# Two fused attention and feed-forward layers: an early router, a first expert on centred activations, and a longer expert pipeline

**Profile.** How to read it: one execution, slowest core, us unless ns; L and a number is a source line. 1 busy time by engine, 2 the same in 40 slices (tenths; PEclk the granted TensorE clock), 3 DMA queues, 4 the chain that set the end, 5 groups by cost and what they waited for, 6 DMA issues and landing times.

```text
span 121.4 us, 2989 instructions; the slowest of 8 cores (120.5 to 121.4 us)
## 1 busy us (share of the span) xinstructions
PE 107.5 (89%) x1143; PEld 85.1 (70%) x1143; DVE 86.9 (72%) x311; ACT 62.9 (52%) x146; POOL 30.9 (25%) x49
## 2 busy tenths in 40 slices
PE   6899999977999999899999999999796899779920
PEld 1268744643998999899999999864264799656600
DVE  0149999374757546999989773677999988877361
ACT  4106689661597679647575666202979842111200
POOL 4102898972000228950000000020001101115210
PEclk9999999999999999999999999999999855555555
DMA  2899999999999999973673000000000000000001
GB/s 57 101 240 294 328 304 342 313 340 334 340 323 316 330 333 327 338 223 91 174 155 105 3 0 0 0 5 0 0 5 0 0 8 0 5 0 5 0 0 43
DMA packets 5071, 17.55 MB, mean 145 GB/s; under 512 B 705, under 2 KB 1025, under 8 KB 5058
## 3 DMA queue, kind: packets, MB, share of 16 engines
q1 hardware_dynamic: 5058, 17.37, 47.5%
HBM read 17.24 MB, written 0.13 MB: 143 GB/s over the span
## 4 chain that ended last, share of the span: by engine, by line
PE 64%; DVE 19%; issue 9%; POOL 3%; ACT 2%; POOLq 1%; DVEq 0%
PE bank L456 16%; PE bank L474 10%; PE bank L338 9%; DVE mx L1266 4%; PE bank L453 4%; PE bank L589 2%; PE bank L369 2%; PE bank L382 2%; PE bank L700 2%; PE bank L707 1%; PE bank L385 1%; PE bank L602 1%; PE bank L648 1%; PE bank L344 1%; DVE nb L1267 1%
## 5 line engine op out<-in xcount | busy, mean ns | idle before, releaser
L456 PE MATMUL bank<-xn,slots 128*128 128x129 f32 x208 | 25.6, 276 | 0.0
L456 PEld LDWEIGHTS bank<-xn,slots 128*128 128x128 f32 x208 | 24.2, 191 | 0.0
L797 ACT ACTIVATE g<-bank,gb 128x129 f32<-128x129 f32 x32 | 10.0, 365 | 11.5 <-PE bank L456 10.8
L338 PE MATMUL bank<-ones 128*128 128x512 f16 x41 | 14.0, 486 | 2.1 <-POOL mhalf L908 1.2
L474 PE MATMUL bank<-h,slots 128*128 128x129 f32 x104 | 13.6, 278 | 0.4 <-DVE h L1098 0.4
L474 PEld LDWEIGHTS bank<-h,slots 128*128 128x128 f32 x104 | 12.4, 191 | 0.9 <-DVE h L1098 0.9
L1103 DVE SCALAR_TENSOR_TENSOR chain<-stage,chain 128x512 f16<-128x512 f32 x13 | 9.7, 761 | 3.8 <-ACT chain L834 3.8
L1082 DVE TENSOR_SCALAR u<-bank,ub 128x129 f32<-128x129 f32 x32 | 9.6, 344 | 2.6 <-PE bank L456 2.5
L338 PEld LDWEIGHTS bank<-ones 128*128 128x128 f16 x41 | 4.7, 122 | 7.5 <-issue 3.5
L925 POOL TENSOR_TENSOR slots<-slots 128x1536 f16<-128x1536 f32 x3 | 9.3, 3104 | 0.0
L982 POOL TENSOR_TENSOR crstd<-cvar,mhalf 128x1 f32<-128x1 f32 x5 | 2.7, 545 | 25.6 <-DVE cvar L1203 25.6
(11 more groups left out here) (255 smaller groups left out, 211.2 us busy)
## 6 DMA issues: line engine op xcount, KB each, us to landing
slots<-in_experts SPq DMA_DIRECT2D x16, 768.0 KB, 19.1
stage<-in_chain SPq DMA_DIRECT2D x13, 256.0 KB, 4.2
pack<-in_pack SPq DMA_DIRECT2D x1, 604.0 KB, 8.8
late<-in_late SPq DMA_DIRECT2D x1, 256.0 KB
xT<-in_xT SPq DMA_DIRECT2D x1, 129.0 KB, 2.3
wkv<-in_wkv SPq DMA_DIRECT2D x1, 128.0 KB, 3.7
out_x<-slots SPq DMA_DIRECT2D x1, 128.0 KB, 1.7
ctx<-in_ctx SPq DMA_DIRECT2D x1, 96.2 KB, 2.4
```

The costliest lines, as they stand in the source:

```text
L338: pe.matmul(b[:, :], ones16[:, :], ones16[:, :].unsqueeze(1).broadcast_to([P, 4, P]), start=True, stop=True)
L456: mm = pe.matmul(o, w32(e, which, kt, m), xn[:, kt, :], start=(kt == 0), stop=(kt == KT - 1))
L797: act.activation(g[:, e % RING, m, :], bank[e % 2][:, m * TC:(m + 1) * TC], ACT.Relu, scale=-1 / WS if split(e) else -1.0, bias=gb[:, e, m ...
```

**Starting point.**

- time before, median of 2 runs: 124.02 us (123.49 to 124.55)
- profiled execution, its own time: 123.39 us
- span of its slowest core: 121.4 us
- TensorE busy: 107.5 us (89%)
- VectorE busy: 86.9 us (72%)
- ScalarE busy: 62.9 us (52%)
- GpSimd busy: 30.9 us (25%)
- granted TensorE clock, mean of a core: 0.870 to 0.896

**Computes.**

```python
x = x + xattn0(ctx, layernorm(x))            # top-k sparse graph attention
x = x + ffn0(layernorm(x))                   # mixture of 16 experts, the part that is changed
x = x + xattn1(layernorm(x), ctx)            # 16 heads, causal
x = x + ffn1(layernorm(x))                   # four-step chain on the last token, then gates

# ffn0, T tokens, H = D = 256, 16 experts, 4 of them with a weight above zero for each token
logits = x @ router_weight.T + router_bias
top_val, top_idx = top_k(logits, 4)
scores = zeros.at[top_idx].set(softmax(top_val))
gate, up = split(x @ gate_up_proj[e] + gate_up_bias[e])     # each expert e
glu = min(gate, 7) * sigmoid(1.702 * min(gate, 7))
out = sum_e scores[e] * ((clip(up, -7, 7) + 1) * glu @ down_proj[e] + down_bias[e])
```

**Change tried.**

- The router's products are made from the raw `x1` instead of `xn`; a 17th column of 1/D gives each token's mean, and the logits are put right on VectorE afterwards: minus mean times the column sums of the router weights (`rwsum`), times 1/deviation, plus bias.
- The own tokens' variances come as one column, by products with `sq` as the stationary side, instead of as a row spread over all partitions. The warming products between the normalization's steps are gone.
- Expert 0 multiplies the centred activations `cen`; its gate and up results are multiplied by 1/deviation (`rstdb`) on VectorE before they are used. Expert 1 is now an fp32 expert and the split ones are 2, 3 and 4.
- LAG is 4: down products run four experts behind. The fifth buffer of `g`, `u`, `t`, `h` is an older tile that is free by then.
- The chain splits begin at expert 7 instead of 5, 13 chunks as before. The first part of the sum for `x1` is issued ahead of the wait for the second half of `adj`.

```diff
-FIRST_SPLIT = 1
+FIRST_SPLIT = 2
-FIRST_CHUNK = 5
+FIRST_CHUNK = 7
-LAG = 3
+LAG = 4
...
-            return [i for i in range(len(GROUPS)) if 2 + i // 2 == e]
+            return [i for i in range(len(GROUPS)) if 3 + i // 2 == e]
...
             norm_mean(1, x1, TC)
-            norm_squares(1)
-            keep_warm(5, bank[6])
-            pe.wait_ge(ln_vare, 1)
-            keep_warm(3, bank[6])
-            norm_spread(1)
-            keep_warm(2, bank[6])
-
-
-            pe.wait_ge(ln_out, 1)
-            for i in range(2):
-                for kt in range(KT):
-                    mm = pe.matmul(bank[6][:, i * NE:(i + 1) * NE], xn[:, kt, i:i + P], rw[:, kt, :], start=(kt == 0), stop=(kt == KT - 1))
+
+            pe.wait_ge(rwsum_ready, 1)
+            for kt in range(KT):
+                pe.matmul(bank[6][:, 0:2 * (NE + 1)], x1[:, kt, 1:TC], rwx[:, kt, :].unsqueeze(1).broadcast_to([P, 2, NE + 1]),
+                          start=(kt == 0), stop=(kt == KT - 1))
+            for kt in range(KT):
+                mm = pe.matmul(bank[6][0:1, 0:NE + 1], x1[:, kt, 0:1], rwx[:, kt, :], start=(kt == 0), stop=(kt == KT - 1))
             mm.then_inc(logit_mm, 1)
+            pe.wait_ge(ln_sq, 1)
+            for kt in range(KT):
+                mm = pe.matmul(bank[7][:, 0:1], sq[:, kt, 1:TC], onesD[:, 0:1], start=(kt == 0), stop=(kt == KT - 1))
+            mm.then_inc(ln_var, 1)
+            for kt in range(KT):
+                mm = pe.matmul(bank[3][:, 0:1], onesD[:, :], sq[:, kt, 0:1], start=(kt == 0), stop=(kt == KT - 1))
+            mm.then_inc(last_sq, 1)
...
                     pe.wait_ge(in_w[e], 16)
+                    if e:
+                        pe.wait_ge(ln_out, 1)
+                    else:
+                        pe.wait_ge(ln_cen, 1)
+                x = xn if e else cen
                 for which, b, read, done in ((1, bank[2 + e % 2], u_raw, up_mm), (0, bank[e % 2], g_done, gate_mm)):
-                    if e >= 2:
+                    if e == 2:
+
+                        pe.wait_ge(first_read, 2 - which)
+                    elif e >= 2:
 
                         pe.wait_ge(read, 2 * (e - 1))
+                    elif e == 0 and which == 0:
+
+                        norm_spread(1)
...
-            norm_variance(1, x1[:, :, :])
-            norm_last(1, xn[:, :, 0])
+            dve.wait_ge(ln_mean, 1)
+            dve.tensor_tensor(cen[:, :, :], x1[:, :, :], over(bank[5][:, 0:TC]), ALU.subtract).then_inc(ln_cen, 1)
+            dve.tensor_scalar(rneg[:, 1:2], bank[5][:, 0:1], bank[5][:, 0:1], EPS, ALU.mult, ALU.subtract)
+            dve.wait_ge(logit_mm, 1)
+            raw = pairs(bank[6][:, 0:2 * (NE + 1)], 2)
+            link("dve", dve, dve.tensor_scalar(rneg[:, 0:1], raw[:, 1, NE:], raw[:, 1, NE:], EPS, ALU.mult, ALU.subtract))
+            dve.wait_ge(ln_var, 1)
+            dve.scalar_tensor_tensor(vare[:, 0:1], bank[7][:, 0:1], 1.0, rneg[:, 0:1], ALU.mult, ALU.subtract).then_inc(ln_vare, 1)
...
+            dve.tensor_scalar(xn[:, :, 0], cen[:, :, 0], rstd[:, 1:2], None, ALU.mult)
             norm_own(1, xn[:, :, 1:TC], 1).then_inc(ln_out, 1)
...
+            dve.wait_ge(rstdb_ready, 1)
+            dve.wait_ge(up_mm, 1)
+            dve.tensor_tensor(u[0][:, :, :], pairs(bank[2][:, 0:KT * TC]), over(rstdb[:, :]), ALU.mult).then_inc(first_read, 1)
+            dve.wait_ge(gate_mm, 1)
+            dve.tensor_tensor(g[0][:, :, :], pairs(bank[0][:, 0:KT * TC]), over(rstdb[:, :]), ALU.mult).then_inc(first_read, 1)
```

More of the change, by code:

```diff
@@ L48 @@
 PS = 1024.0
-FIRST_CHUNK = 5
+FIRST_CHUNK = 7
 KEYS_AT = FIRST_SPLIT + NSPLIT + 1
-LAG = 3
+LAG = 4
 NSTAGE = 4
 PACK = {"identsel": TC, "othersel": TC, "mask": SEQ, "parity": 2, "hmask2": KT * NH, "headrows": D, "pick": NE, "rbias": NE,
-        "rw": KT * NE, "gub": NE * 4, "bdown": D, "in_gamma": KT, "in_beta": KT, "pn_gamma": KT, "pn_beta": KT,
+        "rw": KT * (NE + 1), "gub": NE * 4, "bdown": D, "in_gamma": KT, "in_beta": KT, "pn_gamma": KT, "pn_beta": KT,
         "d1_b": HT, "agg_b": KT, "d2_b": KT}
@@ L123, in chip_program @@
         gub = const("gub").rearrange("p (e c) -> p e c", e=NE)
-        rw = const("rw").rearrange("p (k e) -> p k e", k=KT)
+        rwx = const("rw").rearrange("p (k e) -> p k e", k=KT)
+        rwsum, rneg = sb("rwsum", [P, NE]), sb("rneg", [P, 2])
         top = sb("top", [P, 2, 8])
@@ L151, in chip_program @@
         RING = LAG + 1
-        g, u, t, h = (sb(n, [P, RING, KT, TC]) for n in "guth")
-        hh = sb("hh", [P, RING, 2, KT, TC], F16)
+        g, u, t, h = ([sb(f"{n}{i}", [P, KT, TC]) for i in range(RING - 1)] + [spare] for n, spare in zip("guth", (xT, res0, x2, sq)))
+        hh = sb("hh", [P, NSPLIT, 2, KT, TC], F16)
+        rstdb = mean0
         kT, k16, q16 = sb("kT", [P, KT, SEQ]), sb("k16", [P, 2, KT, SEQ], F16), sb("q16", [P, 2, KT, P], F16)
@@ L209, in chip_program @@
             "ln_x", "ln_mean", "ln_cen", "ln_sq", "ln_var", "ln_vare", "ln_rstd", "ln_spread", "ln_out"))
+        rwsum_mm, rwsum_ready, last_sq, last_vare, last_rstd0, rstdb_ready, first_read = (sem(n) for n in (
+            "rwsum_mm", "rwsum_ready", "last_sq", "last_vare", "last_rstd0", "rstdb_ready", "first_read"))
         w_scaled, w_lo, xhi_ready, xlo_ready = sem("w_scaled"), sem("w_lo"), sem("xhi_ready"), sem("xlo_ready")
@@ L397, in _ @@
             pe.wait_ge(in_pack, 16)
+            for kt in range(KT):
+                mm = pe.matmul(bank[6][:, 0:NE], onesD[:, :], rwx[:, kt, 0:NE], start=(kt == 0), stop=(kt == KT - 1))
+            mm.then_inc(rwsum_mm, 1)
             def warm_rounds(first, last, n):
@@ L410, in _ @@
             warm_rounds(9, 10, 2)
+            into = [bank[4][:, m * TC:(m + 1) * TC] for m in range(KT)]
+            pe.wait_ge(adj_ready, 1)
+            for m in range(KT):
+                pe.matmul(into[m], adj[:, 0, 1 + m * P:1 + (m + 1) * P], identsel, start=(m == 0), stop=False)
+            pe.matmul(into[0], ident, adj[:, 0, 0:TC], start=False, stop=False)
             pe.wait_ge(adj_ready, 2)
             for m in range(KT):
-                o = bank[4][:, m * TC:(m + 1) * TC]
-                pe.matmul(o, adj[:, 0, 1 + m * P:1 + (m + 1) * P], identsel, start=True, stop=False)
@@ L417, in _ @@
-                pe.matmul(o, adj[:, 1, 1 + m * P:1 + (m + 1) * P], othersel, start=False, stop=False)
-                mm = pe.matmul(o, ident, adj[:, m, 0:TC], start=False, stop=True)
-            mm.then_inc(x1_mm, 1)
-            norm_mean(1, x1, TC)
-            norm_squares(1)
-            keep_warm(5, bank[6])
-            pe.wait_ge(ln_vare, 1)
-            keep_warm(3, bank[6])
-            norm_spread(1)
-            keep_warm(2, bank[6])
-            pe.wait_ge(ln_out, 1)
-            for i in range(2):
-                for kt in range(KT):
-                    mm = pe.matmul(bank[6][:, i * NE:(i + 1) * NE], xn[:, kt, i:i + P], rw[:, kt, :], start=(kt == 0), stop=(kt == KT - 1))
@@ L434, in _ @@
-            mm.then_inc(logit_mm, 1)
+                pe.matmul(into[m], adj[:, 1, 1 + m * P:1 + (m + 1) * P], othersel, start=False, stop=False)
+            pe.matmul(into[1], ident, adj[:, 1, 0:TC], start=False, stop=True).then_inc(x1_mm, 1)
+            norm_mean(1, x1, TC)
+            pe.wait_ge(rwsum_ready, 1)
+            for kt in range(KT):
+                pe.matmul(bank[6][:, 0:2 * (NE + 1)], x1[:, kt, 1:TC], rwx[:, kt, :].unsqueeze(1).broadcast_to([P, 2, NE + 1]),
+                          start=(kt == 0), stop=(kt == KT - 1))
@@ new lines, in _ @@
+            for kt in range(KT):
+                mm = pe.matmul(bank[6][0:1, 0:NE + 1], x1[:, kt, 0:1], rwx[:, kt, :], start=(kt == 0), stop=(kt == KT - 1))
+            mm.then_inc(logit_mm, 1)
+            pe.wait_ge(ln_sq, 1)
+            for kt in range(KT):
+                mm = pe.matmul(bank[7][:, 0:1], sq[:, kt, 1:TC], onesD[:, 0:1], start=(kt == 0), stop=(kt == KT - 1))
+            mm.then_inc(ln_var, 1)
+            for kt in range(KT):
+                mm = pe.matmul(bank[3][:, 0:1], onesD[:, :], sq[:, kt, 0:1], start=(kt == 0), stop=(kt == KT - 1))
@@ L455, in gate_up @@
                             for kt in range(KT):
-                                mm = pe.matmul(o, w32(e, which, kt, m), xn[:, kt, :], start=(kt == 0), stop=(kt == KT - 1))
+                                mm = pe.matmul(o, w32(e, which, kt, m), x[:, kt, :], start=(kt == 0), stop=(kt == KT - 1))
                     mm.then_inc(done, 1)
@@ L470, in down @@
                             for wp, hp in ((0, 0), (0, 1), (1, 0)):
-                                mm = pe.matmul(o, w16(e, wp, 2, kt, m), hh[:, e % RING, hp, kt, :], start=False, stop=False)
+                                mm = pe.matmul(o, w16(e, wp, 2, kt, m), hh[:, e - FIRST_SPLIT, hp, kt, :], start=False, stop=False)
                     else:
                         for kt in range(KT):
```

(80 more changed lines are left out.)

**Forecast.** TensorE was taken to bound the kernel from expert 0 to the last down product, so expert 0's start counts. Sum: 3.2 - 0.5 - 0.5 + 0.7 = 2.9 us less, 124.0 to 121.1 us, range 119.7 to 122.9 us.

**After the run.** The edit saved 1.8% of the run time.

| | before | changed |
|---|---|---|
| time, median | 123.51 us (10 runs) | 121.33 us (11 runs, 120.86 to 121.54) |
| ratio | | 0.9823, interval 0.9793 to 0.9853 |
| profiled execution, its own time | 123.39 us | 121.15 us |
| span of its slowest core | 121.4 us | 119.0 us |
| TensorE busy / VectorE / ScalarE | 107.5 / 86.9 / 62.9 us | 107.2 / 86.8 / 63.1 us |

The kernel is 1.8% faster, 2.2 us. The last row is the distance between the two VectorE additions that make `x1` and `x2`: it holds the changed normalization, the router and all experts. What follows `x2` takes as long as before (45.7 us on core 2 before, 45.6 us on core 6 after).

A forecast was written before the change was run, and what follows sets the result against it.

The forecast's parts named there:

- Expert 0 starts 3.2 us earlier: From second normalization's mean to expert 0: eight small products follow directly, about 2.1 us, so expert 0 begins 3.2 us earlier.
- The spread costs 0.5 us on the path: Between up and gate products of expert 0: the spread, formerly run while TensorE waited, now costs its 0.49 us.
- TensorE waits 0.5 us for VectorE at expert 3: At expert 3's up: two deferred scalings of expert 0, about 0.4 us each on VectorE, delay it some 0.5 us.
- The longer pipeline gives back 0.5 to 0.7 us: At 48 to 51 us: down products four experts behind close the wait for h, 0.5 to 0.7 us back.
- The 13 chain splits, begun two experts later, still fit: In the experts: 13 chain splits in eight experts still fit beside the work of TensorE and VectorE; no time charged.
- The clock: TensorE at the start of the experts: the sum has no term for a fall of its granted clock.
- the strongest way to a slower kernel: Start of experts: without warming products the clock falls, some 4 us take twice as long, about 125 us; over 2% slower: 0.04.

**Why the prediction was right in its number and wrong in its account.**

The forecast was 121.1 us, 2.9 us less; measured were 121.33 us, 2.2 us less. That the number is good is luck: two errors cancel, as the gain was put too low and the clock was left at full speed.

**Main cause, stated outright.** No work of the experts was removed. Expert 0 begins 2.7 us after the residual `x1` instead of 5.9 to 7.1 us (6.6 us on the slowest core), and the work of TensorE behind it is fed almost without a gap. On cores that keep their clock the stretch from `x1` to `x2` (the sum that follows the experts) takes 47.2 to 48.0 us instead of 50.8 to 52.1 us. But the chip's time is that of its slowest core, and on some cores (3 of 8 in the profile) TensorE's granted clock falls to 0.50, 1.2 GHz, for about 3.4 us just as expert 0 begins. Those cores end some 2 us later (118.6 to 119.0 us of span; four of the others 116.4 to 117.0 us). With two warming products put into the 0.5 us in which TensorE waits for `x1`, and nothing else changed, no core's clock falls there and the kernel takes 119.86 us. So the change is worth some 3.7 us (123.51 to 119.86), and the clock takes 1.3 to 1.5 us of it back. Two parts of the change keep the early start from being lost again, the down products four experts behind and the later chain splits: with either undone, the kernel is as slow as before.

**Expert 0 starts 3.2 us earlier: right mechanism, undersized.** It was 3.8 us on the core that the forecast was read from (6.55 to 2.73 us after `x1`), and 3.2 to 4.4 us by core. The eight small products of router and variance were priced at 2.1 us by the old router's (1.06 us for four); they took 1.54 us (0.37, 0.18, 0.54, 0.45 us for two each). Most of the difference is the pair that has a single column as its stationary side and takes 0.18 us; the router's other pair, 0.37 us, is shorter than two of the old ones too.

**The spread costs 0.5 us on the path: oversized at full clock.** The spread is the two products that bring 1/deviation to all partitions, now between the up and gate products of expert 0. It took 0.22 us in the chain of waits, and 0.43 us on the cores whose clock had fallen; before, right behind the wait for the power, it was 0.47 us there.

**TensorE waits 0.5 us for VectorE at expert 3, since VectorE has two scalings more: did not happen.** On a core that keeps its clock TensorE is busy all 24.00 us from 27 to 51 us; VectorE was done with its first ups in time.

**The longer pipeline gives back 0.5 to 0.7 us: the term that was misread.** It was taken as a bonus, to be added to the early start. With down products four experts behind and chain splits from expert 7, and nothing else, in the kernel before, the time fell by 1.4 us (122.08 against 123.47), twice the term, and the stretch from expert 0 to `x2` by 1.3 us on every core (44.93 to 43.61). In the whole change, which adds the spread and a wait of 0.3 us to that stretch, it is only 0.46 us shorter on cores that keep their clock (44.47 us); the forecast had it 0.3 us longer. And with these parts undone one at a time the early start is worth nothing: with down products three experts behind again the kernel takes 123.91 us, with the chain splits from expert 5 again its ratio to before is 1.0002. What expert 0 gained, the rest gained only in part. The first `h` is ready 11.8 us after `x1` instead of 13.9 us (35.77 against 38.20 us), 2.1 us earlier, while expert 0 is 3.8 us earlier, as the scores come at the end of the router's chain on VectorE and ScalarE. So with three experts of distance the first down product reaches TensorE before its `h` is there (1.3 us idle, a second wait of 0.7 us, and on the core shown 1.8 us more at a clock that fell behind the first wait). And the weights still arrive at the pace of the DMA: with the early chain splits the first refill of a chunk is asked for while the DMA engines are still full of experts, and takes 9.2 to 12.4 us to land.

**The 13 chain splits, begun two experts later, still fit: right.** TensorE loses 0.3 us to VectorE at 52 to 54 us, and at most 0.2 us besides, though ScalarE waits 2.3 to 5.4 us for refills, by core.

**The clock: the step that failed.** The sum held TensorE's clock at 1.00 throughout, and its fall stood only as the strongest way to a slower kernel, with 4% for slower as a whole. It happened, on 3 of 8 cores in the trace. It did not make the kernel slower, because it was also overpriced: the forecast had 4 us of products take 8 us, but the fall lasted about 3.4 us, and experts 0 and 1 took 5.55 us instead of 4.00 us. The cause named for it, one-column products in place of warming ones, is half of it: with the idle half microsecond ahead of them filled, the same small products leave the clock alone on all cores. In the kernel before, the ten warming products between the steps of the normalization were doing just this work: without them it takes 127.02 us, 3.5 us more.

The Trainium skill, "TensorE: Matmul & The Clock Gate", section "Part 1: The HAM clock gate", says that the gate is set "based on how busy the PE has been recently" and that the monitor runs free of the kernel's start. The traces agree: after the same instructions the clock fell on 3 of 8 cores of the changed kernel, on 3 of 8 with down products three experts behind and on 5 of 8 with the earlier chain splits, a different set of cores each time, and on none with the 0.5 us filled.

**Chances.** Faster by over 2% had 0.58. The ratio, 0.9823, is within 2%, and its interval, 0.9793 to 0.9853, leaves over 2% just open. With the 0.5 us filled and no fall of the clock it was 0.9714 (0.9646 to 0.9782).

**What to carry to other kernels.**

When a change takes filler work away from TensorE, look at the stretch that is left as the clock will see it: narrow products count as busy in the profile, yet with a short wait beside them they can cost the clock on some cores, and on eight cores the slowest one sets the time. Put the filler back where TensorE waits anyway; that was free here and worth 1.5 us, against 0.5 us, hardly clear of the noise, when filler also stood on the path. When a stage is pulled forward, go through all that feeds it (scores, buffers, DMA refills) in its new place in time, since what did not move with it decides whether the gain is kept.

**What the runs showed that was not expected.**

- Two warming products in a wait of 0.5 us decide over 1.5 us of an eight-core kernel.
- "TensorE busy 4.00 of 4.00 us" hid a stretch at half clock: the count of records (23 against 40) and the granted clock showed it.
- One step more in the distance of the down products was worth 2.6 us. Without it every core loses 2.0 us to two waits, and no core is spared a fall of the clock: where it had not fallen at the start of the experts, it fell behind the first wait.
- How long a fallen clock lasts differed with how empty the stretch was: about 3.4 us after small products and a gap; 3.4 to 10 us, by core, after waits of 2.1 us and more without any product.
- Before, one VectorE operation on the way to expert 0, the 128x129 product for the squared mean, took from 0.31 us (expert 0 then began 5.9 us after `x1`) to 1.55 us (7.1 us) on different cores of one execution. On all eight it ended 0.15 to 0.16 us behind GpSimd's 3.1 us operation on the experts' weights that had begun before it, so its length goes by when GpSimd is done. In the changed kernel the start of expert 0 is 2.7 us on every core.

What stays open: whether another arrangement of the small products alone, without filler, would also keep the clock; it was not tried. The early start without either pipeline part, and the move of the 16-bit experts from 1, 2 and 3 to 2, 3 and 4 alone, were not run, so their shares are not known. The kernel before with the pipeline parts alone was 0.8 us faster than the 122.9 us expected of it, which was not traced to single waits.
